# Recommender tower on one core: order of products and layer 1 inside a pass

## The diff under test

In the passes of the loop TensorE runs all four product units of the first tile directly behind the last lookup, and then both halves of layer 1 in one run; before, the order was layer 1 first half, products 0 and 1, layer 1 second half, products 2 and 3. VectorE and ScalarE take the results in the new order. VectorE also empties the first product ahead of the next pass's one-hot 0, and one-hot 1 moves between the two halves of `split_h1`. First and last pass keep TensorE's order; the order of fills in the ring is the same.

```diff
--- before.py
+++ after.py
@@ -548,20 +548,19 @@
                 else:
                     split_zs(i, 0)
                     split_zs(i, 1)
-                if not last:
+                if i_is(i, 0):
                     make_onehot(i + 1, 0)
+                    weight_to_lo(1)
+                take_z(dve, nc.vector.tensor_copy, 0, i, 0, 0)
+                if i_is(i, 0):
+                    weight_to_lo(2)
+                elif not last:
+                    make_onehot(i + 1, 0)
+                take_z(dve, nc.vector.tensor_copy, 0, i, 0, 2)
                 if mlp and not last:
                     split_h1(i, 0)
-                if i_is(i, 0):
-                    weight_to_lo(1)
-                take_z(dve, nc.vector.tensor_copy, 0, i, 0, 0)
-                if i_is(i, 0):
-                    weight_to_lo(2)
-                elif not last:
                     make_onehot(i + 1, 1)
-                if mlp and not last:
                     split_h1(i, 1)
-                take_z(dve, nc.vector.tensor_copy, 0, i, 0, 2)
                 if i_is(i, 0):
                     make_onehot(i + 1, 1)
                 if not last:
@@ -734,16 +733,15 @@
                     if not i_is(i, 0) and t in SPLIT_AFTER:
                         split_zs(i, SPLIT_AFTER.index(t))
                 early = mlp and not last
+                if i_is(i, 0):
+                    act.wait_ge(piece_lo, 2 * NT)
+                take_z(act, nc.scalar.copy, 1, i, 0, 1)
+                if i_is(i, 0):
+                    weight_to_hi(2)
+                take_z(act, nc.scalar.copy, 1, i, 0, 3)
                 if early:
                     take_l1(i, 0)
-                if i_is(i, 0):
-                    act.wait_ge(piece_lo, 2 * NT)
-                take_z(act, nc.scalar.copy, 1, i, 0, 1)
-                if early:
                     take_l1(i, 1)
-                if i_is(i, 0):
-                    weight_to_hi(2)
-                take_z(act, nc.scalar.copy, 1, i, 0, 3)
                 take_turns(i, 1)
                 if early:
                     take_l2(i)
@@ -906,16 +904,13 @@
                         for g in range(TG):
                             turn(i, 0, g)
                 early = mlp and not last
+
+                pe.wait_ge(ring_taken, fill_number(i, ("look", NT - 1)) + 1)
+                for u in range(UNITS):
+                    products(i, 0, u)
                 if early:
                     layer(i, ("l1", 0))
-
-                pe.wait_ge(ring_taken, fill_number(i, ("look", NT - 1)) + 1)
-                products(i, 0, 0)
-                products(i, 0, 1)
-                if early:
                     layer(i, ("l1", 1))
-                products(i, 0, 2)
-                products(i, 0, 3)
                 for g in range(TG):
                     turn(i, 1, g)
                 if early:
```

More of the change, by code:

```diff
@@ L550, in one_pass @@
                     split_zs(i, 1)
-                if not last:
+                if i_is(i, 0):
                     make_onehot(i + 1, 0)
-                if mlp and not last:
-                    split_h1(i, 0)
-                if i_is(i, 0):
                     weight_to_lo(1)
@@ L560, in one_pass @@
                 elif not last:
+                    make_onehot(i + 1, 0)
+                take_z(dve, nc.vector.tensor_copy, 0, i, 0, 2)
+                if mlp and not last:
+                    split_h1(i, 0)
                     make_onehot(i + 1, 1)
-                if mlp and not last:
                     split_h1(i, 1)
-                take_z(dve, nc.vector.tensor_copy, 0, i, 0, 2)
                 if i_is(i, 0):
@@ L736, in one_pass @@
                 early = mlp and not last
-                if early:
-                    take_l1(i, 0)
                 if i_is(i, 0):
@@ L741, in one_pass @@
                 take_z(act, nc.scalar.copy, 1, i, 0, 1)
-                if early:
-                    take_l1(i, 1)
                 if i_is(i, 0):
@@ L746, in one_pass @@
                 take_z(act, nc.scalar.copy, 1, i, 0, 3)
+                if early:
+                    take_l1(i, 0)
+                    take_l1(i, 1)
                 take_turns(i, 1)
```

## The computation

```python
e = stack([tbl_f[ids[:, f]] for f in range(26)], axis=1)     # 2048 x 26 x 128
T = concatenate([r_dense[:, None, :], e], axis=1)            # 2048 x 27 x 128
Z = einsum('bnd,bmd->bnm', T, T)                             # products
z = Z[:, iu0, iu1]                                           # 351 pairs, n < m
h = concatenate([z, r_dense], axis=1)                        # 2048 x 479
h = maximum(h @ W_top1 + b_top1, 0.0)                        # 512
h = maximum(h @ W_top2 + b_top2, 0.0)                        # 256
y = h @ W_top3                                               # 1
```

## Where the time went without the edit

| | |
|---|---|
| time, median of 3 | 364.65 us (364.42 to 368.9) |
| profiled execution, its own time | 365.81 us |
| its span, first to last instruction | 364.0 us |
| mean granted TensorE clock | 0.981 |
| TensorE busy, matmul | 329.6 us (91%) |
| VectorE busy | 237.7 us (65%) |
| ScalarE busy | 174.3 us (48%) |
| GpSimd busy (gathers) | 246.5 us (68%) |
| DMA, mean | 130 GB/s |

### Profiler output for the unedited kernel

One profiled execution on the slowest core, in us unless ns is written; L12 is line 12 of the kernel. 1 busy time (PEld: TensorE's weight loads), 2 busy tenths in 40 slices (PEclk: granted clock), 3 DMA queues, 4 the chain that ended last, 5 costly groups with the idle time before them and its releaser, 6 DMA issues.

```text
span 364.0 us, 10817 instructions
## 1 busy us (share of the span) xinstructions
PE 329.6 (91%) x4208; PEld 315.7 (87%) x4208; DVE 237.7 (65%) x194; ACT 174.3 (48%) x307; POOL 246.5 (68%) x270
## 2 busy tenths in 40 slices
PE   0777677999999999999999999999999999998666
PEld 0767677999899999999899989999899989988565
DVE  5797978977289645967297647965397737922011
ACT  3778565553437253554346252644346253563213
POOL 5777777777777777777777777777777777741200
PEclk9979999999999999999999999999999999999969
DMA  4994787775765637644565445653476545512300
GB/s 128 353 290 144 172 197 153 163 109 103 101 189 127 118 71 153 163 96 100 125 177 124 109 77 178 142 89 109 131 161 123 107 101 179 122 38 65 90 10 0
DMA packets 42640, 47.23 MB, mean 130 GB/s; under 512 B 21148, under 2 KB 34996, under 8 KB 42622
## 3 DMA queue, kind: packets, MB, share of 16 engines
q1 hardware_dynamic: 34222, 29.89, 37.5%
q0 software_dynamic: 8384, 17.09, 17.7%
q10 hardware_dynamic: 16, 0.01, 0.0%
HBM read 38.09 MB, written 8.86 MB: 129 GB/s over the span
## 4 chain that ended last, share of the span: by engine, by line
PE 76%; DMA 6%; SPq 6%; ACT 5%; DVE 4%; issue 3%; DVEq 0%
PE ring L807 35%; PE zps L821 14%; PE ring L796 7%; PE ring L827 6%; PE ring L828 5%; PE ring L829 5%; DMA bounce<-zb 3%; DVE onehot L492 2%; SPq L247 2%; DMA zb<-tbl 2%; SPq L255 2%; PE ring L887 2%; ACT xt L617 1%; DMA zs<-bounce 1%; ACT xt L628 1%
## 5 line engine op out<-in xcount | busy, mean ns | idle before, releaser
L439 POOL DMA_INDIRECT emb<-tbl,idx x256 | 242.0, 945 | 79.9 <-issue 77.1
L492 DVE TENSOR_TENSOR onehot<-ids_wide,row_of 128x2048 fp32r<-128x2048 int32 x80 | 179.3, 2281 | 27.0 <-PE ring L807 18.0
L807 PE MATMUL ring<-onehot,table 128*128 128x256 f32 (+1 forms) x1280 | 165.1, 289 | 18.5 <-DVE table L533 11.0
L807 PEld LDWEIGHTS ring<-onehot,table 128*128 128x128 f32 (+1 forms) x1280 | 159.4, 196 | 19.9 <-issue 11.9
L628 ACT COPY xt<-ring 128x256 f32<-128x256 f32 x80 | 54.9, 689 | 73.7 <-PE ring L807 73.4
L821 PEld LDWEIGHTS zps<-xt 128*54 128x54 f32 x2048 | 53.8, 130 | 12.1 <-ACT xt L617 3.0
L821 PE MATMUL zps<-xt 128*54 128x54 f32 x2048 | 57.7, 214 | 5.8 <-ACT xt L617 2.5
L478 DVE COPY zb<-zps 118x432 f32<-118x432 f32 x32 | 19.3, 603 | 41.5 <-PE zps L821 40.0
L617 ACT COPY xt<-ring 128x512 f32<-128x512 f32 (+1 forms) x80 | 44.7, 648 | 0.7 <-PE ring L796 0.2
L827 PE MATMUL ring<-zs_hi,w_hi 117*128 117x256 f32 (+2 forms) x128 | 38.1, 298 | 4.6 <-DVE zs_lo L525 4.6
L828 PE MATMUL ring<-zs_lo,w_hi 117*128 117x256 f32 (+2 forms) x128 | 37.3, 291 | 0.0
(11 more groups left out here) (50 smaller groups left out, 171.1 us busy)
## 6 DMA issues: line engine op xcount, KB each, us to landing
ids_wide<-ids_rows SPq DMA_DIRECT2D x80, 128.0 KB, 6.4
bounce<-zb SPq DMA_DIRECT2D x32, 182.2 KB
emb<-tbl,idx POOLq DMA_INDIRECT x256, 5.3
zb<-tbl SPq DMA_DIRECT2D x7, 448.0 KB
bounce<-zb SPq DMA_DIRECT2D x30, 87.8 KB
zs<-bounce SPq DMA_DIRECT2D x84, 27.0 KB
zs<-tbl SPq DMA_DIRECT2D x3, 448.0 KB
emb<-dense SPq DMA_DIRECT2D x16, 64.0 KB
```

What stands on the lines that cost most here:

```text
L439: pool.indirect_dma_start(emb[:, k, x, :], None, tables[f], bass.IndirectOffsetOnAxis(ap=idx[:, k, f:f + 1].bitcast(U32), axis=0),).then_i ...
L492: nc.vector.tensor_tensor(onehot[:, slot_of(i, t), :, :], ids_wide[:, t % SLOTS, :].unsqueeze(1).to_broadcast([P, TC, NS]), row_of[:].unsq ...
L807: last = nc.tensor.matmul(ps[:, 0:NS], table[0:kk, t, h, c, :], onehot[0:kk, slot_of(i, t), c, :], start=(c == 0 and h == 0), stop=(c == T ...
```

## Timing with the edit

Slower: a run takes 2.9% more time than it did.

| | before | changed |
|---|---|---|
| time, median | 364.53 us | 375.47 us (374.71 to 375.88) |
| ratio to before, 95% interval | | 1.0287 (1.0252 to 1.0323): slower |
| span of the profiled execution | 364.0 us | 373.1 us |
| length of a loop pass, layer 2 to layer 2 on TensorE | 40.21 to 40.25 us | 42.08 to 42.15 us |
| mean granted TensorE clock | 0.981 | 0.985 |

A forecast was written before the change was run, and what follows sets the result against it. TensorE was taken to set the loop's pace; about 0.6 us before the products and 0.5 us behind layer 1 made 1.1 us in six passes, stated as 6.8 us, on 364.65 us: 371.4 us, range 368 to 374.5 us.

The forecast's parts named there:

- TensorE bounds the loop, so nothing can be won and waits can be uncovered: Loop passes: TensorE waits only twice from 80 to 330 us, both in the last pass; the change can only uncover waits.
- The wait for the last lookup's copy: Before the first product: ScalarE's copy, hidden by layer 1's first half, gets uncovered; 0.75 us idle, about 0.6 us net a pass.
- one switch fewer: Between products and layer 1 on TensorE: one change of work less gives back an estimated 0.1 to 0.2 us a pass.
- The evictions keep up with four products in one run: Products of the first tile: all four units run without a gap, as in the last pass.
- The wait behind layer 1: From transposes to layer 2: 2.5 us and two semaphores against 2.15 us, so layer 2 comes some 0.5 us later.
- A one-hot between relu and subtraction: Behind layer 1: VectorE's one-hot getting between these two steps would make the loss grow; no size given.
- The sum: Whole kernel: 1.1 us in each of six passes, 6.8 us on 364.65 us, giving 371.4 us, slower by 1.9%.
- The way to the other side: VectorE's earlier eviction and transpose spacing leave an unmeasurable net loss or small gain, about 364 us; no separate chance given.

## Afterwards

### Why the prediction was right in direction and too small

**The main cause.** TensorE sets the pace of the loop and had no wait there; the change took away what covered two handovers. One is ScalarE's copy of the last lookup, which the products need and which layer 1's first half used to hide. The other is the chain behind layer 1: ScalarE's relu, VectorE's subtraction, and ScalarE's copies of the transposed banks, which two products used to hide. The kernel lost 10.9 us (364.53 to 375.47 us, ratio 1.0287, interval 1.0252 to 1.0323), and the traces account for 1.88 us in each of six passes, 11.3 us. With both handovers taken care of, by layer 1's first half ahead of the products (and VectorE's and ScalarE's work in the order that goes with it) and by ScalarE not waiting for VectorE's subtraction, the kernel took 364.95 us, ratio 1.0002 (0.9978 to 1.0025), though all four products still stood in one run. The second handover alone was taken care of in two ways: with two products back between layer 1 and the transposes the kernel took 370.02 us, with the stop on ScalarE taken away 369.62 us. With the first handover alone taken care of it took 372.59 us: two passes were 0.94 us shorter than in the changed kernel (41.17 against 42.11 us), but one was longer, 43.01 us, because layer 1's input came late.

**TensorE bounds the loop, so nothing can be won and waits can be uncovered: right.** TensorE's busy time stayed (329.6 and 330.0 us), and its waits between 80 and 330 us went from two in the last pass to two places in every pass. The Trainium skill, "Trainium Kernel Development and Optimization", section Performance Expectations, calls matmul busy time a bad metric for how close a kernel is to roofline, because matmuls are pipelined; the traces here agree, as it was the same in both kernels while the time differed by 10.9 us. Busy time also ran over part of the gaps: the idle time shown at the first product was 0.83 to 0.88 us, and the stretch from start to start grew by 1.00 us.

**The wait for the last lookup's copy: right, a little too small.** It was priced from the last pass, which had the new order already and showed 0.75 us of idle, less 0.1 to 0.2 us for one switch fewer, 0.6 us net. Measured: 1.00 us from start to start, less 0.19 us in the run of products and layer 1 together, 0.81 us net. The idle time shown in a row was taken for the price; the distance between starts is the price. The trace before had it: in its last pass the products started 22.04 us behind the first lookup, and in its loop passes layer 1 started 21.12 us behind it, 0.92 us less.

**The evictions keep up with four products in one run: right, but it hangs on VectorE's new order.** The last pass, from which it was read, has no one-hot beside its products. With the one-hot ahead of the first eviction again, and the products directly behind the lookups, the kernel took 383.72 us, and TensorE waited up to 2.24 us at the third product. Where half of layer 1 stood ahead of the products, the one-hot could stand there without such a wait (364.95 us).

**The wait behind layer 1: right mechanism, half the size; this is the step that failed.** The forecast was that layer 2 comes some 0.5 us later, from 1.4 us for relu and subtraction plus 1.1 us for two copies against 2.15 us of transposes. Measured it came 1.04 us later: 3.19 us from the first transpose to layer 2. In the same pieces: 0.15 us because the 1.4 us run from the end of the last matmul (130.83 us), while the transposes start at 130.68; 1.36 us up to the subtraction's end; 0.25 us until ScalarE, told of it, starts to copy; and 1.43 us for two copies and the step to layer 2. The forecast summed 2.5 us and left some 0.15 us for the two handovers by semaphore that it named. Against the 2.5 us the measured 3.19 us are 0.7 us more: the overlap of starts (0.15 us), ScalarE's handover (0.25 us) and the steps around the copies (0.33 us beyond the 1.1 us). So the terms that failed are the handovers and steps of this chain, put at 0.15 us and measured at some 0.7 us together. A one-hot between relu and subtraction, named as a risk, was not it: the relu ended at 131.47 and the subtraction began at 131.50 us.

**The sum.** Forecast 1.1 us a pass and 6.8 us in all (six times 1.1 is 6.6), 371.4 us; measured about 1.9 us a pass and 10.9 us. The range ended at 374.5 us, 1 us short, since both terms missed the same way. The way to the other side, that the earlier eviction and the transposes' spacing would absorb the gate, did not show: the transposes had 1.47 us of work in free banks, and the bank was released 1.51 us behind their start, with the copies still to come.

### What to carry to other kernels

Where one engine never waits, each block on it covers some handover beside it; before blocks are regrouped, write down for each seam the chain of other engines that must finish, and compare it with the work that will stand there. Price such a chain from start to start, with every handover in it as a term (here 0.25 us from VectorE's end to ScalarE's start), not from the operations' durations. An in-order helper engine that waits for another one holds up all that stands behind it: here, moving that wait to the engine that needs it (369.62 us) was worth as much as moving 1.74 us of products (370.02 us).

### What was not expected of the hardware

The granted TensorE clock fell inside a run of matmuls, behind short idle times only. In the kernel with layer 1's first half ahead of the products and the one-hot ahead of both subtractions (379.58 us), TensorE idled 0.85, 0.20 and 0.40 us at the transposes and at layer 2; in two of six passes the clock then fell to its lower level (1.2 of 2.4 GHz) inside layer 2, and the 24 matmuls took 4.5 us instead of 3.0 us, some with starts 0.21 us apart instead of 0.12. Nearly the same idle times in the other four passes brought no fall. In the kernel with the one-hot ahead of the first eviction (383.72 us) the clock's mean was 0.63 from 212.4 to 217.0 us, right behind an idle time of 2.24 us. The Trainium skill, "TensorE: Matmul & The Clock Gate", Part 1, says that the clock is gated to half when TensorE has been idle and let go again by work; the two levels and the recovery under work agree with these rows, and the first of these kernels shows a fall behind idle times of under 1 us each. What separates the passes with a fall from those without is open. The changed kernel had a clock of 1.00 all through its loop, so this is no part of its loss.
